# The running minimum of the negated key maximum: two SBUF tensors against one tensor and a per-partition scalar

### What is the reference?

```python
x = x + conv(_ln_c(x), w_qkv, w_out, b_out, g)
# in conv:
q = softmax(q, axis=-2) * scale
k = softmax(k, axis=-1)              # over n = h * w = 16384 positions
context = einsum('bhdn,bhen->bhde', k, v / n)
out = einsum('bhde,bhdn->bhen', context, q)
# then out projection, normalisation over channels, residual; then
t = t + ffn(_ln_t(t), W, V, gamma, beta)   # batch norm and a scan over 2048 steps
```

### Which lines change?

The fold takes `ncmax` as its only tensor operand; the earlier column of `nmax` comes in as a scalar for each partition. The result, the engine, the order and the semaphores are the same.

```diff
                     dve.wait_ge(kc_max, S.upto(2))
-                    dve.tensor_tensor(nmax[:, p:p + 1], nmax[:, 1 - p:2 - p], ncmax[:], ALU.min).then_inc(k_max, 1)
+                    dve.tensor_scalar(nmax[:, p:p + 1], ncmax[:], nmax[:, 1 - p:2 - p], None, ALU.min).then_inc(k_max, 1)
                     dve.wait_ge(q_max, S.upto(2))
```

### What does the profiler show before the change?

How to read it: one execution, slowest core, us unless ns; L and a number is a source line. 1 busy time by engine, 2 the same in 40 slices (tenths; PEclk the granted TensorE clock), 3 DMA queues, 4 the chain that set the end, 5 groups by cost and what they waited for, 6 DMA issues and landing times. The chain is left out here.

```text
span 5049.9 us, 147380 instructions
## 1 busy us (share of the span) xinstructions
PE 4850.0 (96%) x38766; PEld 4491.2 (89%) x38766; DVE 4028.0 (80%) x13465; ACT 3900.6 (77%) x10328; POOL 3787.5 (75%) x5133
## 2 busy tenths in 40 slices
PE   7999999999999999999999999999986999999996
PEld 6799999999999999999999999899876999999996
DVE  7899999999999999999999999999964444444442
ACT  5788888888888888888888888888874666666664
POOL 6688887888887878888887888888762666666764
PEclk9999999999999999999999999999998999999998
DMA  2355555555555545555554555555475689888897
GB/s 59 94 147 149 143 146 143 145 145 146 144 147 143 148 142 146 146 142 149 143 148 141 147 144 147 143 146 149 134 199 223 167 243 262 211 240 243 248 244 158
DMA packets 1692439, 821.25 MB, mean 163 GB/s; under 512 B 1095328, under 2 KB 1623584, under 8 KB 1689936
## 3 DMA queue, kind: packets, MB, share of 16 engines
q1 hardware_dynamic: 1690528, 816.80, 57.5%
q10 hardware_dynamic: 1584, 0.79, 0.1%
HBM read 413.17 MB, written 270.01 MB: 135 GB/s over the span
## 5 line engine op out<-in xcount | busy, mean ns | idle before, releaser
L502 POOL TENSOR_TENSOR x_t<-x_t,y 128x512 f32<-128x512 f32 x512 | 769.3, 1527 | 425.4 <-ACT y L436 425.4
L436 ACT ACTIVATE y<-bank,zbias 128x128 f32<-128x128 f32 x2112 | 776.9, 368 | 387.7 <-PE bank L402 255.5
L458 DVE TENSOR_TENSOR th_t<-x_t,bank 128x512 f32<-128x512 f32 x528 | 528.6, 1042 | 645.0 <-PE bank L373 563.8
L402 PE MATMUL bank<-y,VT 128*128 128x128 f32 x4216 | 869.2, 289 | 11.0 <-issue 10.3
L380 PE MATMUL bank<-th_t,WzT 128*128 128x128 f32 x4224 | 805.2, 277 | 13.0 <-DVE th_t L458 12.8
L662 PEld LDWEIGHTS bank<-WqT,xh 128*128 128x128 f32 x4096 | 538.7, 192 | 245.3 <-issue 245.3
L402 PEld LDWEIGHTS bank<-y,VT 128*128 128x128 f32 x4216 | 671.6, 189 | 59.7 <-issue 13.2
L787 ACT ACTIVATE thT<-bank,srstd 128x128 f32<-128x128 f32 x1920 | 548.6, 369 | 191.2 <-POOL srstd L878 190.9
L805 ACT ACTIVATE onT<-bank,orstd 128x128 f32<-128x128 f32 x1920 | 548.9, 369 | 135.9 <-POOL orstd L897 135.3
L380 PEld LDWEIGHTS bank<-th_t,WzT 128*128 128x128 f32 x4224 | 635.5, 193 | 20.3 <-DVE th_t L458 20.2
L919 POOL TENSOR_TENSOR rstd<-veps,minus_half 128x4 f32<-128x4 f32 x512 | 531.4, 1038 | 76.2 <-POOL veps L915 1.2
(11 more groups left out here) (150 smaller groups left out, 11285.5 us busy)
## 6 DMA issues: line engine op xcount, KB each, us to landing
xin<-in_x SPq DMA_DIRECT2D x512, 256.0 KB, 2.9
qin<-q_image SPq DMA_DIRECT2D x512, 256.0 KB, 2.7
x2in<-in_x SPq DMA_DIRECT2D x512, 256.0 KB, 2.9
x_scratch<-x1o SPq DMA_DIRECT2D x1024, 128.0 KB, 2.1
out<-x_t SPq DMA_DIRECT2D x256, 512.0 KB, 6.6
r_t<-r_scratch SPq DMA_DIRECT2D x51, 32.0 KB, 2.1
r_scratch<-rS SPq DMA_DIRECT2D x3, 256.0 KB, 20.9
r_scratch<-rS ACTq DMA_DIRECT2D x3, 256.0 KB, 21.5
```

The costliest lines, as they stand in the source:

```text
L402: pe.matmul(z_b[c][g % 2][:, u * CC:(u + 1) * CC], VT[:], last, start=False, stop=(u == GS - 1), skip_group_check=True).then_inc(pre_ps[c], 1)
L436: act.activation(y[c][:, g % RING, u, :], z_b[c][g % 2][:, u * CC:(u + 1) * CC], ACT.Sigmoid, bias=zbias[:]).then_inc(y_sb[c], 1)
L458: dve.tensor_tensor(th_t[c][:, g % 2].rearrange("p u (x q) -> p u x q", x=XP), x1_t[q][:, c * CC:(c + 1) * CC, h * GS:(h + 1) * GS].rearra ...
L502: pool.tensor_tensor(dst, dst, y[c][:, g % RING, :, :].rearrange("p u (x q) -> p q x u", x=XP), ALU.add).then_inc(slot_free[c], 1)
```

### How long did it take before?

| | before |
|---|---|
| time, median of 3 (lowest to highest) | 5049.28 us (5045.28 to 5052.09) |
| profiled execution, span | 5049.9 us |
| TensorE matmul busy | 4850.0 us, 96% |
| VectorE busy | 4028.0 us, 80% |
| ScalarE busy | 3900.6 us, 77% |
| GpSimd busy | 3787.5 us, 75% |

### What was expected?

The prediction took TensorE to set the pace where the change acts. 27 us from long steps and 12 us from image starts, together about 39 us, gave 5,010 us, with a range of 4,988 to 5,051.

### Did it help?

The kernel now needs 0.78% less time.

The changed kernel takes 5007.35 us (median of 5 runs, 5005.52 to 5010.61) against 5049.28 us before: a ratio of 0.9922, with a 95% interval from 0.9910 to 0.9934. The profiled execution's span is 5008.8 us.

The account below looks back on a forecast made before the run.

Parts of the forecast that it names:

- the wait was for GpSimd, through the second SBUF input: Running minimum on VectorE: with two SBUF tensors it waits for GpSimd; with one tensor and a scalar, 150 to 200 ns.
- it costs through VectorE's later work: GpSimd's queue begins each step waiting for VectorE's statistics, which stand behind the running minimum; about 0.3 us of VectorE per step.
- VectorE's time as such is mostly hidden behind TensorE: Of the about 0.3 us of VectorE saved per step, most is hidden because TensorE sets the pace.
- The terms of the sum: Two savings in the first half of the kernel, 27 us for long steps and 12 us for image starts, together about 39 us.
- The loop term: Long step, one in four: 0.24 us saved in each of about 110 passes of the loop, giving 27 us.
- The start term: After each image's start VectorE is behind and catches up: 0.8 us less there, over 15 images 12 us.
- The strongest rival: The new form of the running minimum keeps the same wait; time stays at 5,048 us; one chance in four.
- the other: The new form waits out a whole GpSimd operation each time, VectorE paces the step: 5,120 us; chance of slower 0.06.

### Why the kernel became faster, and where the prediction was right and wrong

The main cause: the old fold read two columns from SBUF and could not finish while GpSimd was inside xhT, its 1.04 us normalisation of a chunk; the new one, with one tensor and a per-partition scalar, does not wait. Of the 512 old folds 377 started inside an xhT, and 376 of these ended with it, at the median 13 ns behind its end; the other 135 took 148 to 159 ns. Of the new folds 474 start inside an xhT, and none takes longer than 215 ns. The steps in which the two passes over the images overlap went from 3457.6 to 3413.6 us together. That accounts for the 42 us of the result, less 1.7 us lost in the first image.

**That the wait was for GpSimd, through the second SBUF input: right.** A one-column minimum of two SBUF tensors, added to the changed kernel with its result unused, lasted 894 ns at the median and brought the kernel to 5127.6 us; with one of the two columns in PSUM it lasted 148 ns and the kernel took 5010.0 us. The Trainium skill says the same on the page "SBUF — State Buffer", in "Who interferes with whom": a VectorE instruction with two SBUF inputs contends with a GpSimd instruction that reads SBUF, while one with at most one SBUF input, outside the two-port modes, does not. This case's traces agree, with 894 against 148 ns. The page also says that a tensor-scalar operation can enter a two-port mode and then contend; the new fold shows no sign of it, with 202 to 215 ns over 512 executions, just above the 150 to 200 that were forecast.

**That it costs through VectorE's later work, and not through the bias of exp(k): right.** In the kernel before, ScalarE's exp(k) waited for the fold 37 times, 65.3 us in all:

```profile
who waited for it (us, times):
  ACT ek L813: 65.3, 37
```

All 37 lie in the first image, where nothing was gained; in the steps that became 44.0 us shorter exp(k) never waited for the fold. And in the kernel with the added SBUF minimum the fold stayed at 204 ns and its result early, and the time was lost all the same. The path can be read there as a ring: the minimum ends when GpSimd's xhT ends, the statistics behind it end 2.27 us later, GpSimd starts on them 0.23 us later and reaches the end of its next xhT 4.78 us after that. That is 7.28 us, and the median step lasts 7.30 us, while a step that TensorE paces lasts 7.05. The wait made VectorE depend on GpSimd, which depends on VectorE. Before the change, away from the starts of the images, a step of 7.30 us came once in each loop pass of four steps, behind a step in which VectorE had stood still for about 0.25 us with no wait that the profile shows (`<-issue`). These rows show such a pair of steps: the gap, the fold that waited (its row ends with xhT, at 1992.29), and the fold of the next step, which started just ahead of xhT:

```profile
1987.51 0.89 DVE L1005 BATCH_NORM_STATS2 bn<-bank 128x6 f32<-128x128 f32 x4 [0.25 <-issue]
...
1991.24 1.04 POOL L904 TENSOR_TENSOR xhT<-xTs,rstd 128x512 f32<-128x512 f32 x1
1991.42 0.87 DVE L1073 TENSOR_TENSOR nmax<-nmax,ncmax 128x1 f32<-128x1 f32 x1
...
1998.48 0.15 DVE L1073 TENSOR_TENSOR nmax<-nmax,ncmax 128x1 f32<-128x1 f32 x1
1998.53 1.04 POOL L904 TENSOR_TENSOR xhT<-xTs,rstd 128x512 f32<-128x512 f32 x1
```

**That VectorE's time as such is mostly hidden behind TensorE: right in the steady steps.** A reduction that added a fixed 0.30 us of VectorE to each step, the mean of what the change removed, cost 14.3 us over the stretch where the old waits had cost 44.0 (19 us by the medians of the runs). And leaving the fold out altogether gained 1.3 us there.

**The terms of the sum: each wrong in size, and their errors cancel.** I had 27 us for one long step in each pass of the loop and 12 us for the catching up after each image's start. From the starts of the matmul L625 over eleven whole images of 32 steps, against 7.052 us a step, the 13 steps from the slow one at an image's start ran over by 5.15 us before and 3.49 after, and the other 19 by 1.40 before and 0.03 after. Over 15 images that is about 25 us for the starts (1.66 each) and 20 us for the loop passes (1.37 each). The loop term was too large in its count: 110 passes are over seven an image, while about five stand behind the start's steps; the excess of a pass, 1.37 / 5 = 0.27 us, was close to the 0.24 of the forecast. The start term was half of what it should have been: it was an estimate that rested on no row. That the 39 us came so near to the measured 42 is therefore partly luck. Before the change VectorE stood still for 3.28 us at the start of one image (a gap with no wait in it, ahead of 2019.01 us), and the old fold then waited, with 1.03 us in its row, so the wait came on top just where VectorE had most to make up.

**What the sum left out: the first image.** The old fold took 148 to 159 ns in all 37 executions up to the first L625, where the second pass begins, so there was no wait to remove, and the new form takes 203 to 215. Exp(k), which waits for the fold there, waited 68.6 us in place of 65.3, and the first image ended 1.7 us later. This stretch is sensitive to whatever lies ahead of exp(k): without the fold it was 25 us shorter.

**The strongest rival, that the new form would wait as the old one did, did not come about.** It had one chance in four. Nor did the other, that the new form would wait out a whole GpSimd operation each time: its longest execution is 215 ns.

What stays open: why VectorE is late in one step of a loop pass. The trace of the kernel before shows a gap of 0.25 us with no wait in it, ahead of the input's statistics, in the step before the long one. In most passes such a gap stands ahead of VectorE's first operation of the pass, so it recurs with the loop. No run took it away, and after the change it is still there, mostly at 0.25 or 0.29 us, in passes whose steps all last 7.05 us.

### What carries over to other kernels?

When a tiny VectorE operation has a median several times its shortest time, lay its end beside GpSimd's ends before counting it as work. If they coincide and both inputs lie in SBUF, pass one as a per-partition scalar or keep one in PSUM. Price such a wait by the ring that it closes, and not by its mean: here the same 0.30 us as plain work cost between a third and a half as much.

### What did the hardware show that I had not expected?

The one-column minimum with a per-partition scalar takes 204 ns where the two-tensor form, when nothing holds it, takes 148; yet in the first image, where neither waits, VectorE's next operation starts 121 and 119 ns (medians) after the one and the other. Not every GpSimd operation held the two-SBUF fold: nine old folds ended 130 to 466 ns before the end of GpSimd's `rstd` (128x4, 1.04 us), which they had started in, and took 148 to 151 ns. And how much such a minimum waits depends on where it meets xhT: among the executions that started inside xhT the added one met it 0.07 us after its start and lasted 981 ns, the old fold 0.50 us after and lasted 553 (all medians).
